# A two-layer Perceiver block: the delta rule's front in a lane of its own on one PSUM bank, weight sums on ScalarE, a shorter rounding, and a later start of the level products

### Which function is being tuned?

```python
def ternary_quant(w):                        # three weights of the first feed-forward, 682x256 each
    s = jnp.mean(jnp.abs(w))
    q = jnp.clip(jnp.round(w / s), -1.0, 1.0) * s
    return w + jax.lax.stop_gradient(q - w)
...
# fifth sublayer: gated delta rule, 6 heads of 32
q = _causal_depthwise_conv(einsum('btd,kd->btk', x, Wq), conv_q)   # 4 taps, then silu; k and v alike
q = _l2norm(q.reshape(B, T, H, dk)); k = _l2norm(k.reshape(B, T, H, dk))
beta = sigmoid(x @ Wb);  g = -exp(A_log) * softplus(x @ Wa + dt_bias)
def step(S, inputs):
    S = S * exp(g_t)[..., None, None]
    kv = einsum('bhk,bhkv->bhv', k_t, S)
    u = b_t[..., None] * (v_t - kv)
    S = S + einsum('bhk,bhv->bhkv', k_t, u)
    return S, einsum('bhk,bhkv->bhv', q_t * scale, S)
...
o = o * rsqrt(mean(o * o) + EPS) * o_norm_w * silu(gate)
...
# sixth sublayer: 8 experts of width 176, the best two of each row weighted by a softmax
for e in range(E):
    h = silu(x @ W1[e].T) * (x @ W2[e].T)
    y = y + w[..., e:e + 1] * (h @ W3[e].T)
```

### What does the change do?

Lane c is cut in two. The new lane e holds the delta rule's layer norm, the q, k and v projections, convolution, gates, decays and silu; lane c keeps the rest, from `c.natural` on. FIRST and TURNS are written anew for five lanes, so that lane e of one tile stands beside the last part of lane c of the tile before. Lane e works in one bank (PC's third): the projections' second part waits until the first part's three taps have been taken, and then overwrites the same bank. Lane c has the other two banks, so that the experts go round in two banks and not three, as do the transposes after them. The buffers of both parts lie apart in LC.

The weight sums go from VectorE to ScalarE, as `Abs` with an accumulator. Rounding takes three VectorE passes and not four. `c.mask` on DVE forms the first term of the inverse before the second masked product, the level masks on POOL wait for that term, and the first level product waits also for the second masked product.

```diff
-FIRST = {"d": "d.stats", "a": "a.norm_in", "b": "b.stats", "c": "c.stats0"}
+FIRST = {"d": "d.stats", "a": "a.norm_in", "b": "b.stats", "e": "e.stats", "c": "c.natural"}
...
-                yield "c.norm5"
+                yield "e.norm5"
...
+                    else:
+                        pe.wait_ge(s["conv"], nth(t, CK - 2, 2 * CK - 2))
                     for f in range(3 * part, min(3 * part + 3, QKVC)):
-                        last = chunks(PC[:, part, (f % 3) * P:(f % 3 + 1) * P],
-                                      lambda c: Wqkv[:, c, f * P:(f + 1) * P], lambda c: XNT["c"][:, c], DC)
+                        last = chunks(PC[:, 2, (f % 3) * P:(f % 3 + 1) * P],
+                                      lambda c: Wqkv[:, c, f * P:(f + 1) * P], lambda c: XNT["e"][:, c], DC)
...
-                    if e > 2:
-                        pe.wait_ge(s["m_g"], nth(t, e - 3, NE))
+                    if e > 1:
+                        pe.wait_ge(s["m_g"], nth(t, e - 2, NE))
                     for j, Wm in enumerate((W1m, W2m)):
-                        last = chunks(PC[:, e % 3, j * EH:(j + 1) * EH], lambda c: XNT["c"][:, c],
+                        last = chunks(PC[:, e % 2, j * EH:(j + 1) * EH], lambda c: XNT["c"][:, c],
                                       lambda c: Wm[:, c, e * EH:(e + 1) * EH], DC)
...
+            def weight_sum(k):
+
+                m = (W13[:, 0].rearrange("p c n -> p (c n)"), W13[:, 1].rearrange("p c n -> p (c n)"),
+                     W2[:].rearrange("p c n -> p (c n)"))[k]
+                act.wait_ge(s["ld_f0"], 16 * 4)
+                act.wait_ge(s["prep_pool"], 1)
+                return act.activation((W1m, W2m, W3m)[k][:].rearrange("p c n -> p (c n)")[:, 0:DC * FFC * P], m, ACT.Abs,
+                                      accum_out=small[:, 1 + k:2 + k])
...
                     yield f"a.keys{half}"
+                    if t == 0 and half == 0:
+                        weight_sum(0)
+                        weight_sum(1)
...
                 norm_T(t, "a", 0, PA[:, 1])
+                if t == 0:
+                    weight_sum(2).then_inc(s["prep_act"], 1)
...
-                then(dve.tensor_scalar(below, m, scales[:, 6 + k:7 + k], None, ALU.is_lt))
-                then(dve.scalar_tensor_tensor(above, m, scales[:, 3 + k:4 + k], below, ALU.is_gt, SUB))
-                then(dve.scalar_tensor_tensor(above, above, scales[:, k:k + 1], m, MUL, SUB))
-                dve.tensor_tensor(m, m, above, ADD).then_inc(s["ternary"], 1)
+                dve.tensor_scalar(below, m, scales[:, 6 + k:7 + k], scales[:, k:k + 1], ALU.is_lt, MUL)
+                then(dve.tensor_scalar(above, m, scales[:, 3 + k:4 + k], scales[:, k:k + 1], ALU.is_gt, MUL))
+                dve.tensor_tensor(m, above, below, SUB).then_inc(s["ternary"], 1)
...
-                pool.wait_ge(s["atp"], nth(t))
+                pool.wait_ge(s["tri"], nth(t, 1, 2))
...
+                    if k == 0:
+                        pe.wait_ge(s["pmp"], nth(t))
                     product(PC[:, 0], AL[:, k], TP, s["lz_ps"])
```

More of the change, by code:

```diff
@@ L34 @@
 TURNS = """
[L35 to L44, removed]
+b.o6 a.av0_out c.m1 b.o7 a.scale3 c.m2 c.m3 b.oT_last a.normf c.m4 b.up0 b.up1 e.stats e.scale d.pool0 c.m5
+a.up0 a.up0_1 e.norm5 d.pool1 a.up1 e.qkv0 e.conv2 e.conv1 a.up1_1 e.conv0 d.scale a.up2 c.m6 c.m7 a.up2_1
+e.qkv1 e.gba e.softplus a.down0 a.down1 d.rep a.down2 b.stats c.gT0 c.gT1 b.kl e.decay e.conv_a b.keysT0
+b.keysT1 c.gT2 c.down0 e.decays b.kleftT e.conv_b e.dts c.down1 e.silu b.scale0 c.down2 b.mask a.norm_in
+b.normq c.natural a.keys0 a.scale1 b.qc c.kqT a.stats2 c.unit a.keys1 b.q0 a.scale2 b.rope0 b.q1 b.rope1 b.q2
+b.rope2 c.kqT_1 b.q3 a.norm0 c.gram b.rope3 b.qT0 b.qT1 a.krope0 c.mask a.krope1 a.qk0 b.qT2 b.qT3 a.v0 b.s0
+c.lz0 a.s0_0 c.lt0 b.s1 b.p0 c.lz1 b.p0_1 a.s0_1 b.s2 a.krope2 a.krope3 a.at0_0 c.lt1 b.p1 b.p1_1 b.o0 a.at0_1
+c.lz2 b.s3 b.p2 a.krope c.lt2 a.klrope b.p2_1 b.o1 c.apply0 b.s4 b.p3 b.p3_1 c.apply1 b.o2 a.s0_2 c.apply2
+b.s5 c.apply3 a.s0_3 b.p4 c.onorm b.p4_1 b.o3 a.at0_2 a.at0_3 c.onorm_scale b.s6 b.p5 c.oT b.p5_1 d.stats b.o4
+c.out b.s7 b.p6 c.scale1 b.p6_1 a.av0 c.norm6 b.o5 c.route b.p7 b.p7_1 a.av0_T c.route_probs c.m0
 """.split()
@@ L195, in view @@
             return v
-        LANES = "abcd"
+        LANES = "abcde"
         st = {n: sb(f"st_{n}", [P, 6]) for n in LANES}
@@ L201, in perceiver_kernel @@
         ve = {n: sb(f"ve_{n}", [P, 2]) for n in LANES}
-        stat = {n: sb(f"stat_{n}", [P, 64]) for n in "abc"}
-        XN = {n: sb(f"XN_{n}", [P, D]) for n in LANES}
-        XNT = {n: sb(f"XNT_{n}", [P, DC, P]) for n in "abc"}
+        stat = {n: sb(f"stat_{n}", [P, 64]) for n in "abce"}
+        XN = {n: sb(f"XN_{n}", [P, D]) for n in "abd"}
+        XNT = {n: sb(f"XNT_{n}", [P, DC, P]) for n in "abce"}
         XA = sb("XA", [P, D])
@@ L210, in perceiver_kernel @@
         LB = sb("LB", [P, 6922])
-        LC = sb("LC", [P, 5824])
+        LC = sb("LC", [P, 6168])
+        XN["e"] = LC[:, 768:768 + D]
+        XN["c"] = LC[:, 4760:4760 + D]
         xin = [sb(f"xin{u}", [P, D]) for u in range(2)]
@@ L254, in perceiver_kernel @@
         CTH = view(LC, 640, QKVC, P)
[L255 to L259, removed]
-        AL = view(LC, 0, len(LEVELS), SH, S)
-        MIDC = 3520
+        GB = view(LC, 1280, SV + 2 * SH)
+        GTH = view(LC, 1484, SV + 2 * SH)
+        GS = view(LC, 1688, SH, SD)
+        DTI = view(LC, 1880, SH, S)
+        DTS = view(LC, 2072, SH, S)
+        ATP = view(LC, 2264, SH, S)
+        PMP = view(LC, 2456, SH, S)
+        AL = view(LC, 0, len(LEVELS), SH, S)
+        MAIN = 2648
+        QKVN = view(LC, MAIN, 3 * SH, SD)
+        SQ = view(LC, MAIN + 576, 2 * SH, SD)
+        KQT = view(LC, MAIN + 960, 6, P)
+        MIDC = MAIN + 1728
         NAT = view(LC, MIDC, 3 * SH, SD)
         BV = view(LC, MIDC + 576, SH, SD)
[L264 to L271, removed]
+        TP = view(LC, MIDC + 768, SH, S)
+        XP = view(LC, MIDC + 960, SH, S)
+        ZP = view(LC, MIDC + 1152, SH, S)
         GL, DEX = ATP, PMP
@@ L275, in perceiver_kernel @@
         UU = view(LC, MIDC + 384, SH, SD)
-        ON = view(LC, MIDC + 1728, SH, SD)
-        OSQ = view(LC, MIDC + 1920, SH, SD)
+        ON = view(LC, MIDC + 768, SH, SD)
+        OSQ = view(LC, MIDC + 960, SH, SD)
         ONT = view(LC, MIDC, 2, P)
[L279 to L282, removed]
+        MT = view(LC, MAIN, 2, EH)
+        MU = view(LC, MAIN + 2 * EH, 2, EH)
+        MG = view(LC, MAIN + 4 * EH, MH)
+        GT = view(LC, MAIN + 4 * EH + MH, MHC, P)
         Wo_x = view(LB, 0, XH, D)
@@ L315, in nth @@
             return n * t + k + 1
-        LNS = {"a": 3, "b": 1, "c": 2, "d": 1}
-        LNT = {"a": 2, "b": 1, "c": 2}
+        LNS = {"a": 3, "b": 1, "c": 1, "d": 1, "e": 1}
+        LNT = {"a": 2, "b": 1, "c": 1, "e": 1}
         def flow(lane):
@@ L426, in rstd @@
             def rstd(t, lane, k):
-                pool.wait_ge(s[f"ln_var_{lane}"], nth(t, k, LNS[lane]))
+                pool.wait_ge(s[f"ln_stats_{lane}"], nth(t, 3 * k + 2, 3 * LNS[lane]))
                 pool.tensor_tensor(ve[lane][:, 1:2], ve[lane][:, 0:1], mhalf[:, 0:1], ALU.pow).then_inc(s[f"ln_rstd_{lane}"], 1)
@@ L480, in lane_b @@
                 if t == 0:
-                    pool.wait_ge(s["prep_act"], 5)
+                    pool.wait_ge(s["prep_act"], 6)
                 if t > 0:
@@ L501, in lane_b, with lane_e @@
                                        ADD).then_inc(s["qrope"], 1)
[L503 to L506, removed]
+            def lane_e(t):
+                yield "e.scale"
+                rstd(t, "e", 0)
+                yield "e.decays"
+                if t > 0:
+                    pool.wait_ge(s["apply_ps"], nth(t - 1, 3, 4))
                 pool.wait_ge(s["gates"], nth(t, 5, 7))
                 pool.tensor_tensor(GL, const("incl").unsqueeze(1).to_broadcast([P, SH, S]),
-                                   stat["c"][:, 36:42].unsqueeze(2).to_broadcast([P, SH, S]), MUL).then_inc(s["gl"], 1)
-                yield "c.dts"
+                                   stat["e"][:, 36:42].unsqueeze(2).to_broadcast([P, SH, S]), MUL).then_inc(s["gl"], 1)
+                yield "e.dts"
                 pool.wait_ge(s["dexp"], nth(t))
@@ L516, in lane_c @@
                                    MUL).then_inc(s["dts"], 1)
+            def lane_c(t):
                 yield "c.unit"
@@ L531, in lane_c @@
                 yield "c.scale1"
-                rstd(t, "c", 1)
-            play(lane_d, lane_a, lane_b, lane_c)
+                rstd(t, "c", 0)
+            play(lane_d, lane_a, lane_b, lane_e, lane_c)
         @block.tensor
@@ L718, in lane_b @@
                         if t == 0:
-                            pe.wait_ge(s["prep_act"], 5)
-                            pe.wait_ge(s["prep_done"], 5)
+                            pe.wait_ge(s["prep_act"], 6)
+                            pe.wait_ge(s["prep_done"], 4)
```

(116 more changed lines are left out.)

73 lines of the change are left out of this document (38 added, 35 removed).

### What did one profiled run look like?

One profiled execution on the slowest core, in us unless ns is written; L12 is line 12 of the kernel. 1 busy time (PEld: TensorE's weight loads), 2 busy tenths in 40 slices (PEclk: granted clock), 3 DMA queues, 4 the chain that ended last, 5 costly groups with the idle time before them and its releaser, 6 DMA issues.

```text
span 1490.0 us, 41484 instructions
## 1 busy us (share of the span) xinstructions
PE 1377.3 (92%) x16706; PEld 1151.5 (77%) x16706; DVE 953.9 (64%) x3696; ACT 739.8 (50%) x2134; POOL 385.5 (26%) x616
## 2 busy tenths in 40 slices
PE   4789999999999999999999999999999999997947
PEld 3567796978879797878979697887969788794836
DVE  5857666676666667766666766666666766654532
ACT  1265636546463645646463654646364564634421
POOL 2041405041230505033050504214050412303010
PEclk8699999999999999999999999999999999997957
DMA  9410000010000001010000001000000100000000
GB/s 283 158 55 1 31 8 31 2 37 2 14 26 8 31 2 37 2 37 3 8 31 8 31 2 37 3 8 31 9 31 1 37 2 5 3 4 2 1 5 4
DMA packets 29127, 38.44 MB, mean 26 GB/s; under 512 B 12927, under 2 KB 23081, under 8 KB 28937
## 3 DMA queue, kind: packets, MB, share of 16 engines
q1 hardware_dynamic: 28936, 35.80, 7.4%
HBM read 33.69 MB, written 2.10 MB: 24 GB/s over the span
## 4 chain that ended last, share of the span: by engine, by line
PE 77%; DVE 12%; ACT 6%; issue 4%; POOL 1%; DMA 0%; SPq 0%; POOLq 0%; DVEq 0%
PE psx L543 32%; PE psx L761 7%; PE psx L897 6%; PE psx L961 5%; PE psx L829 4%; PE psx L767 3%; PE psx L708 3%; PE psx L755 2%; PE psx L636 2%; ACT mask L1049 2%; PE psx L746 1%; PE psx L645 1%; PE psx L955 1%; DVE LC L1473 1%; PE psx L588 1%
## 5 line engine op out<-in xcount | busy, mean ns | idle before, releaser
L1070 ACT ACTIVATE LB<-LB,stat_b 128x257 f32<-128x257 f32 x256 | 128.5, 504 | 65.3 <-DVE stat_b L1377 64.4
L429 POOL TENSOR_TENSOR ve_c<-ve_c,mhalf 128x1 f32<-128x1 f32 x32 | 17.3, 541 | 529.3 <-DVE ve_c L1238 529.3
L761 PE MATMUL psx<-LB 128*128 128x257 f32 x512 | 137.6, 391 | 1.5 <-DVE XN_b L1394 0.7
L543 PE MATMUL psx<-KR,LB 128*128 128x64 f32 x1024 | 131.7, 272 | 2.9 <-DVE stat_b L1377 1.3
L543 PEld LDWEIGHTS psx<-KR,LB 128*128 128x128 f32 x1024 | 124.8, 191 | 7.7 <-DVE stat_b L1377 6.7
L1377 DVE CUSTOM_DVE_ANT_0 LB<-mask,psx 128x257 f32<-128x257 f32 x256 | 104.4, 421 | 36.2 <-PE psx L761 35.6
L897 PEld LDWEIGHTS psx<-LC 32*32 32x32 f32 x7680 | 85.6, 109 | 46.7 <-issue 28.5
L897 PE MATMUL psx<-LC 32*32 32x32 f32 x7680 | 103.9, 198 | 14.0 <-DVE LC L1510 6.7
L1029 ACT ACTIVATE LA<-psx 128x256 f32<-128x256 f32 x48 | 18.4, 384 | 177.6 <-PE psx L543 177.6
L761 PEld LDWEIGHTS psx<-LB 128*128 128x128 f32 x512 | 86.5, 189 | 19.3 <-issue 7.4
L543 PE MATMUL psx<-W1m,XNT_c 128*128 128x176 f32 x512 | 99.0, 316 | 0.0
(11 more groups left out here) (259 smaller groups left out, 3274.3 us busy)
## 6 DMA issues: line engine op xcount, KB each, us to landing
CT<-in_ctxT SPq DMA_DIRECT2D x32, 514.0 KB, 4.5
xin<-in_x SPq DMA_DIRECT2D x16, 128.0 KB, 2.1
LB<-in_W_o SPq DMA_DIRECT2D x1, 2048.0 KB, 10.6
out<-XC SPq DMA_DIRECT2D x16, 128.0 KB, 1.7
W1m<-in_W1T SPq DMA_DIRECT2D x1, 1408.0 KB, 6.8
W2m<-in_W2T SPq DMA_DIRECT2D x1, 1408.0 KB, 10.3
W3m<-in_W3T SPq DMA_DIRECT2D x1, 1408.0 KB, 13.8
segi<-in_itok SPq DMA_DIRECT2D x64, 0.5 KB, 3.6
```

What stands on the lines that cost most here:

```text
L543: last = mm(o, lhs(c), rhs(c), start=c == 0, stop=c == n - 1)
L761: mm(PB[:, q, 0:T], QT[:, b, (2 * pb + q) * P:(2 * pb + q + 1) * P], KT[:, b], start=True, stop=True).then_inc(s["s_ps"], 1)
L1070: act.activation(EX[k % 2][:, q], EX[k % 2][:, q], ACT.Exp, bias=stat["b"][:, m:m + 1], scale=-1.0, accum_out=stat["b"][:, m + 2:m + 3]).t ...
```

### How fast was the old version?

| | |
|---|---|
| median of 3 executions | 1490.72 us (1488.52 to 1491.47) |
| the profiled execution: its time, its span | 1491.79 us, 1490.0 us |
| busy: PE, weight loads, DVE, ACT, POOL | 1377.3, 1151.5, 953.9, 739.8, 385.5 us |
| chain that ended last, by engine | PE 77%, DVE 12%, ACT 6%, issue 4%, POOL 1% |
| sums of absolute weights (line 1212, three on DVE) | 28.91 to 33.97 us of the span |
| first key eviction on ACT; ACT idle before it | 26.93 us; 9.32 us |
| experts' third product (line 961), PE busy in all, 352 matmuls | 83.5 us |
| granted TensorE clock, mean of the span | 0.97; 0.69 from 25 to 66 us, 1.00 from 66 to 1304 us, 0.82 from 1392 to 1440 us, 0.66 from 1440 us on |

### What was predicted before the run?

The prediction took DVE to bound the head, TensorE the 14 turns, and one tile's lone chain the tail. From 1490.7 us it took 7, 7 and 5 us: 1471.7, predicted as 1472 us, range 1459 to 1486 us.

### What happened to the run time?

Run time went down by 3.3%.

The kernel after takes 1441.2 us (median of 4, 1440.68 to 1442.18), against 1491.1 us before in the same rounds: ratio 0.9668, 95% interval 0.9657 to 0.9679, 50 us less. The forecast was 1472 us with a range of 1459 to 1486 us: the direction held, but the 19 us forecast are less than half of the 50 us measured.

The account below looks back on a forecast made before the run.

Parts of the forecast that it names:

- A turn can give at most 2.3 us: In the 14 alike turns: TensorE is busy in 83.10 of 85.43 us, so 2.3 us is the most a turn saves.
- I count 0.5 us: In the turns: the saving expected per turn after allowing for some waits put back, 14 times, -7 us.
- the wait for silu should mostly go: In the turns: TensorE's waits for the delta rule's silu and transposes mostly vanish, the front being spread over more of the turn.
- 14 turns at 0.5 us: The term for all alike turns between head and tail: -7 us.
- Head: Start of the kernel, paced by DVE: rounding saves 6 us, moving the weight sums 1 us more, -7 us.
- The price of the rounding: In the head: rounding one matrix takes 3.7 us instead of 6.4, for three matrices; 6 of 8 us counted.
- Tail: Last tile's chain: the preceding tile's experts, transposes and third product fill about 9 us; longer chain, lost filling; -5 us.
- The way to end slower: In the 14 turns: TensorE waits for experts' gating and taps, 1.6 us a turn, 22 us, giving 1501 us; slower 0.08.

### Why was the prediction right in direction and too small?

**The cause of the gain.** Before, the delta rule's front (norm, projections, convolution, gates, silu) could only begin when the experts of the tile before had been added, and the transposes behind it used its result 16.7 us later. Alone, at the end of the run, the same chain took 16.2 us, an estimated 14.5 us at the turn's higher clock. So its own latency set when its result came, and in every turn TensorE waited 1.3 us for silu, 0.5 us for lane a's norm and 0.3 us for the unit keys. The change sets the front beside the experts of the tile before: it now has 24.8 us, and ends 2.9 us before it is needed. TensorE's idle time fell from 2.4 to 0.2 us a turn, and 13 turns together became 31.9 us shorter, of the 50.6 us by which the two spans differ. What shows it is the same small piece of work (1.7 us of tanh on ScalarE) put into the front's chain of both kernels: the kernel before went from 1492.1 to 1536.2 us, 2.9 us a turn; the kernel after went from 1441.2 to 1445.8 us, at most 0.3 us a turn, and its profiled turns stayed at 82.5 us.

**"A turn can give at most 2.3 us" was right, "I count 0.5 us" was the step that failed.** The bound came from TensorE's busy 83.10 of 85.43 us, and the turns gave 2.45 us each: 2.2 us of idle time and 0.2 us of busy time. The forecast said that the wait for silu should mostly go, and then counted 0.5 us, a fifth of the bound, for waits that two banks for the experts and one for the projections might put back. No row priced those waits, and none came: TensorE was idle for 0.2 us a turn. 14 turns at 0.5 us were 7 us; the 13 even ones brought 31.9, and the 25 us between the two are most of the 31 us that the forecast fell short. The forecast had named the wait for silu and hadn't asked how much room the new order gives it; the list of stages answers that, since between the front's first stage and the transposes now stand the last three experts, their transposes and the third product.

**Lanes and banks by themselves bring nothing.** Five lanes with the new banks and all else of the change, but the front again behind the experts, took 1614.3 us, with turns of 93.6 us. One bank makes the front longer: its second projection and the decays' matmul wait for the taps. In the new order, beside the experts, TensorE didn't wait for them in the 13 turns. Nor did four lanes gain by moving the transposes back: with the query projection and half of the keys ahead of them the kernel took 1538.1 us; the wait for silu fell from 23.6 to 2.7 us, and the next waits grew by more, one of them, 14.4 us, because this order leaves nothing between lane b's norm and the projection that needs it. Whether some other order of four lanes would reach the 83.2 us turn wasn't tried and stays open.

**Head: -7 us forecast, -7.6 us measured up to tile 0's cross-attention, for half of the reasons.** The forecast gave all of it to the weight sums and the rounding. These alone brought that point 4.0 us forward, and the whole kernel 1.0 us (1490.6 against 1491.6 us, not beyond the measurement). The price of the rounding was right: 3.9 us a matrix, forecast 3.7. What was mis-sized is how much of it lay on the path: with 8.6 us less of DVE work between 25 and 66 us, TensorE came into its place, at a granted clock of 0.71. Its 48 matmuls of the up-projections took 7.9 us there. The other 3.6 us came with the rest of the change and weren't forecast.

**Tail: -5 us forecast, -7.3 us measured** over the last tile's turn and the end. The last three experts and the third product fill the front's gap, as argued: TensorE was idle there for 32.6 us and not 42.9. The first turn gave 3.9 us more, with 49 fewer matmuls in it, since the same part of the experts' work now stands behind it; with it the ends give 11.2 us.

**The way to end slower** (22 us of waits for gating and taps) didn't come about in the new order. With five lanes and one bank in the old order the waits for the taps did come, and the turn was 8 us longer.

**The later start of the level products** was given no term, and has none: with it undone, the kernel took 1442.4 against 1441.2 us, each within 2 us from its lowest to its highest time.

### What carries over to other kernels?

When the busiest engine is idle for 2 us in every turn, look up what ended those waits, follow that chain back to where it starts, and compare its time there with its time alone, at the end of the run. If both are nearly the same, latency probably bounds the turn; a small delay put into the chain tests it. Then let the chain start earlier, beside other work, even if it thereby gets longer. In this kernel two orders that only moved the end of the chain later put other waits in the place of the first.

An order in which in-order engines share a list can't be changed on one engine's reckoning. One order here took 1689.5 us, since a mask of 3.71 us on GpSimd stood ahead of a small operation that TensorE needed; with that operation ahead of the mask it took 1614.3 us. And a stage that is moved away leaves the two beside it next to each other: if the second needs the first one's result, a new wait opens there.

### What did the runs show of the hardware that I had not expected?

A wait of TensorE can cost more than its length. In the kernel before it idled 1.27 us ahead of the transposes and its granted clock stayed at 1.00. With 1.7 us more ahead of silu it idled 2.54 us, its granted clock then was 0.50 (1.2 GHz) from 770.8 to 773.0 us, five matmuls took 1.41 and not 0.86 us, and a turn grew by 2.9 us for a wait that was 1.3 us longer; 1.2 us of that is more busy time for the same matmuls. It needed no single long wait: with the transposes moved behind the keys, the longest idle time just before the clock fell was 1.12 us, TensorE having been busy for 1.38 of 3 us. The Trainium skill ("TensorE: Matmul & The Clock Gate", section "What's actually happening") gives the clock the two rates 1.2 and 2.4 GHz and lets idle time bring the lower one. The trace agrees on both.

DVE's subtraction in the first term of the inverse (128x192) took 1.45 us at the end of the kernel before, where GpSimd wrote the level masks at the same time, and 0.37 us in the kernel after, where the masks start behind it. That was the end alone. In a turn the same line took 0.36 us before (at 756.24 us) and 0.49 us after (at 822.89 us), so there the later masks brought it nothing, and with the masks back in their earlier place the kernel took 1442.4 us, the same within the measurement.
